# Attention and mixture layer: softmax reciprocals by way of device memory, normalisations on another engine, in a new order

**Profile.** One profiled execution on the slowest core, in us unless ns is written; L12 is line 12 of the kernel. 1 busy time (PEld: TensorE's weight loads), 2 busy tenths in 40 slices (PEclk: granted clock), 3 DMA queues, 4 the chain that ended last, 5 costly groups with the idle time before them and its releaser, 6 DMA issues.

```text
span 1229.2 us, 25101 instructions
## 1 busy us (share of the span) xinstructions
PE 1119.0 (91%) x9242; PEld 718.3 (58%) x9242; DVE 895.1 (73%) x2275; ACT 859.3 (70%) x1793; POOL 813.1 (66%) x728
## 2 busy tenths in 40 slices
PE   3789999989899998989999899899989999899997
PEld 2465566556565565745657566565566556575565
DVE  6667487875768767787677966788487866878557
ACT  2478776587756877568775787758876687757871
POOL 3485875586756767657675688657695668576760
PEclk9999999999899999989999999999999999999998
DMA  5211201021111120111110111001111011111100
GB/s 161 60 35 36 65 35 32 18 79 43 40 31 39 57 60 32 32 49 48 57 39 18 56 59 57 23 35 48 49 57 31 29 54 41 48 40 39 49 14 10
DMA packets 40934, 55.46 MB, mean 45 GB/s; under 512 B 7398, under 2 KB 18920, under 8 KB 40812
## 3 DMA queue, kind: packets, MB, share of 16 engines
q1 hardware_dynamic: 37340, 50.90, 13.3%
q10 hardware_dynamic: 3472, 2.95, 0.8%
HBM read 5.60 MB, written 2.10 MB: 6 GB/s over the span
## 4 chain that ended last, share of the span: by engine, by line
PE 64%; DVE 17%; ACT 10%; issue 4%; POOL 2%; DMA 1%; SPq 1%; ACTq 1%; DVEq 0%; POOLq 0%
PE work L1707 9%; PE work L1734 8%; PE work L1722 8%; DVE fnmax L1467 7%; PE work L1629 6%; PE work L1784 6%; PE work L1631 5%; PE work L1630 5%; PE work L1750 4%; ACT fpt L1298 4%; PE work L1759 4%; PE work L1774 3%; ACT pn L1340 3%; DVE work L1589 2%; PE work L1742 2%
## 5 line engine op out<-in xcount | busy, mean ns | idle before, releaser
L1467 DVE TENSOR_REDUCE fnmax<-work 128x2 f32<-128x1024 f32 x256 | 301.9, 1218 | 68.4 <-PE work L1759 67.9
L1201 POOL TENSOR_TENSOR raw<-raw,cos_t 128x512 f32<-128x512 f32 x128 | 164.1, 1282 | 251.5 <-DMA swapped<-raw 233.9
L1340 ACT ACTIVATE pn<-work,nmax 128x512 f32<-128x512 f32 (+3 forms) x512 | 264.5, 533 | 89.3 <-DVE nmax L1589 86.8
L1298 ACT ACTIVATE fpt<-work 128x1024 f32<-128x1024 f32 x256 | 252.6, 1029 | 65.1 <-PE work L1774 58.9
L1589 DVE CUSTOM_DVE_ANT_0 work<-work,causal 128x512 f32<-128x512 f32 (+3 forms) x512 | 236.3, 519 | 81.1 <-PE work L1707 80.9
L1722 PE MATMUL work<-consts,pn 128*128 128x128 f32 x1280 | 173.1, 279 | 6.6 <-DVE fnmax L1467 3.5
L1205 POOL TENSOR_TENSOR raw<-raw,swapped 128x512 f32<-128x512 f32 x128 | 163.8, 1280 | 10.0
L1722 PEld LDWEIGHTS work<-consts,pn 128*128 128x128 f32 x1280 | 143.4, 142 | 40.4 <-DVE fnmax L1467 8.3
L1202 POOL TENSOR_TENSOR swapped<-swapped,sin_t 128x512 f32<-128x512 f32 x128 | 166.0, 1297 | 0.0
L1216 POOL TENSOR_TENSOR qk_l<-raw,qk_h 128x512 fp32r<-128x512 f32 x128 | 162.9, 1280 | 2.7
L1352 ACT COPY pt<-work 128x1024 f32<-128x1024 f32 x128 | 129.2, 1020 | 36.8 <-PE work L1722 36.2
(11 more groups left out here) (155 smaller groups left out, 1939.8 us busy)
## 6 DMA issues: line engine op xcount, KB each, us to landing
swapped<-raw SPq DMA_DIRECT2D x256, 128.0 KB, 2.0
fqs<-fqn SPq DMA_DIRECT2D x96, 128.0 KB, 2.7
x_in<-in_L_attn_x_dram SPq DMA_DIRECT2D x8, 256.0 KB, 4.2
out_dram<-x_in SPq DMA_DIRECT2D x7, 256.0 KB, 2.5
fpt<-in_L_attn_W_qkv_dram ACTq DMA_DIRECT2D x3, 512.0 KB, 6.0
pt<-in_L_ffn_We_dram ACTq DMA_DIRECT2D x1, 512.0 KB, 9.6
wout<-in_L_attn_W_out_dram ACTq DMA_DIRECT2D x1, 512.0 KB, 12.4
out_dram<-x_in SPq DMA_DIRECT2D x2, 128.0 KB, 1.8
```

What stands on the lines that cost most here:

```text
L1201: nc.gpsimd.tensor_tensor(raw[:, n % 3], raw[:, n % 3], cos_t[:], ALU.mult)
L1298: nc.scalar.activation(fpt[:, ((b * G + g) * T + i) % FP, 2 * r:2 * r + 2].rearrange("p h n -> p (h n)"), bank_of(("fst", b, g, i), 2 * r, 2),
L1340: ins = nc.scalar.activation(pn[:, h, PN_AT[j]:PN_AT[j] + n], bank_of(("sc", b, c, unit), h)[:, at:at + n], ACT.Exp, scale=-1.0, bias=nmax ...
L1467: nc.vector.tensor_reduce(fnmax[:, j, 2 * r:2 * r + 2, 0:1], bank_of(("fsm", b, g, j), 2 * r, 2).rearrange("p (f n) -> p f n", f=2), AX.X, ...
```

**Timings so far.**

- median of 3 runs: 1239.34 us (1231.85 to 1239.82)
- profiled execution: 1231.06 us, span 1229.2 us
- granted TensorE clock: 0.986 of full speed
- PE (TensorE matmul) busy: 1119.0 us, 91%
- DVE (VectorE) busy: 895.1 us, 73%
- ACT (ScalarE) busy: 859.3 us, 70%
- POOL (GpSimd) busy: 813.1 us, 66%

**Computes.**

```python
xn = layernorm(x)                                   # 8 x 512 x 128, float32
# branch 1: causal attention, 16 heads of 64, rotary q and k
scores  = where(tril, rotary(q) @ rotary(k).T / 8, -1e9)
weights = softmax(scores)                           # e / sum(e)
y1      = (weights @ v).reshape(8, 512, 1024) @ W_out
# branch 2: attention with 16 heads of 8, then 2 of 8 experts
x2      = xn + layernorm(attention(xn) @ Wo + bo) * g1 + be1
moe     = sum over the top 2 experts of prob * (x2 @ We[e] + bexp[e])
y2      = x2 + layernorm(moe) * g2 + be2
out     = x + y1 + y2
```

**Modification.**

`fan`, `rT` and `rb` are gone. `inv` now takes the reciprocals into a tile of 32 columns and turns it on VectorE in blocks of 32 by 32. `lput` (SyncE's queue) stores it to a buffer in device memory, `lget` loads it back into `l_wide`, each row spread over the 64 partitions of its head. The three normalisations `xn`, `nm1`, `nm2` go from VectorE to ScalarE, as one activation a tile with scale 1/sigma and bias -mean/sigma; VectorE makes -mean and GpSimd multiplies it by 1/sigma. All lists (`PLACE`) and banks (`PSUM`) are laid out anew; some small tiles are packed together.

```diff
 ENGINE = {
-    "PE": (..., "tq", "pv", "rT", "ao"),
-    "ACT": (..., "raw", "vc", "exp", "tpe", "fan", "rb"),
-    "DVE": (..., "ln", "xn", ..., "ln1", "nm1", ..., "ln2", "nm2", "max", "tqe", "inv", "div", "yadd"),
-    "SP": ("swap", "fdup", "store", "load"),
+    "PE": (..., "tq", "pv", "ao"),
+    "ACT": (..., "raw", "vc", "xn", "nm1", "nm2", "exp", "tpe"),
+    "DVE": (..., "ln", ..., "ln1", ..., "ln2", "max", "tqe", "inv", "div", "yadd"),
+    "SP": ("swap", "lput", "lget", "fdup", "store", "load"),
...
-        l_sum = sb("l_sum", [P, 2, T, 2])
-        l_inv = sb("l_inv", [P, T, 2])
+        l_sum = sb("l_sum", [P, 2, 2, T])
+        l_inv = sb("l_inv", [P, STRIP])
+        shift = sb("shift", [P, 3, T])
+        l_turned = nc.dram_tensor("l_turned", [2, STRIP, P], F32, kind="Internal").ap()
...
# SyncE
+                elif kind == "lput":
+                    c = x_[2]
+                    wait(sp, after("inv", b, c))
+                    wait(sp, landed("lget", *ring(2, b, c, NC)))
+                    sp.dma_start(l_turned[c % 2].rearrange("c (a r) -> a c r", a=QUADS), l_inv[:]).then_inc(lput_done[c % 2], 16)
+                elif kind == "lget":
+                    c = x_[2]
+                    wait(sp, landed("lput", b, c))
+                    wait(sp, after("div", *ring(1, b, c, NC)))
+                    for h in range(2):
+                        sp.dma_start(l_wide[h * DH:(h + 1) * DH], l_turned[c % 2, h * T:(h + 1) * T].rearrange("(a c) n -> a (c n)", a=1)
+                                     .broadcast_to([DH, S])).then_inc(lget_done[c % 2], 16)
# GpSimd, rs0, rs1, rs2
-                    nc.gpsimd.tensor_tensor(rstd[:, n], spread[:, n], power[:], ALU.pow).then_inc(done[kind], 1)
+                    nc.gpsimd.tensor_tensor(rstd[:, n], spread[:, n], power, ALU.pow).then_inc(pool_link, 1)
+                    links += 1
+                    pool.wait_ge(pool_link, links)
+                    nc.gpsimd.tensor_tensor(shift[:, n], shift[:, n], rstd[:, n], ALU.mult).then_inc(done[kind], 1)
# ScalarE, xn, nm1, nm2
+                for t in range(T):
+                    ins = nc.scalar.activation(dst(t), src(t), ACT.Identity, scale=rstd[:, n, t:t + 1], bias=shift[:, n, t:t + 1])
-                elif kind == "fan":
-                    c = x_[2]
-                    wait(act, after("inv", b, c))
-                    wait(act, after("div", *ring(1, b, c, NC)))
-                    nc.scalar.copy(l_wide[:].rearrange("p (t h n) -> p t h n", t=T, h=2),
-                                   l_inv[:].unsqueeze(3).broadcast_to([P, T, 2, DH])).then_inc(done["fan"], 1)
-                elif kind == "rb":
-                    c = x_[2]
-                    wait(act, after("rT", b, c))
-                    nc.scalar.copy(l_wide[:], bank_of(("rT", b, c))).then_inc(done["rb"], 1)
# VectorE
+                nc.vector.tensor_scalar(shift[:, n].unsqueeze(2), moments[:, n, :, 0:1], -1.0, None, ALU.mult)
-                for t in range(T):
-                    ins = nc.vector.tensor_scalar(dst(t), src(t), moments[:, n, t, 0:1], rstd[:, n, t:t + 1],
-                                                  ALU.subtract, ALU.mult)
                 elif kind == "inv":
                     c = x_[2]
                     wait(dve, *(after("exp", b, c, unit, h) for unit in range(3) for h in range(2)))
-                    wait(dve, after("fan", *ring(1, b, c, NC)))
-                    nc.vector.reciprocal(l_inv[:], l_sum[:, c % 2]).then_inc(done["inv"], 1)
+                    wait(dve, landed("lput", *ring(1, b, c, NC)))
+                    nc.vector.reciprocal(l_inv[:, 0:2 * T], l_sum[:, c % 2].rearrange("p h t -> p (h t)")).then_inc(dve_link, 1)
+                    dve.wait_ge(dve_link, link())
+                    nc.vector.transpose(l_inv[:], l_inv[:]).then_inc(done["inv"], 1)
                 elif kind == "div":
-                    wait(dve, after("rb", b, c))
+                    wait(dve, landed("lget", b, c))
                     wait(dve, after("pv", b, c))
# TensorE
-                elif kind == "rT":
-                    c = x_[2]
-                    wait(pe, after("fan", b, c))
-                    for t in range(T):
-                        ins = nc.tensor.transpose(psum[:, tile(t)], l_wide[:, tile(t)], ident)
-                    ins.then_inc(done["rT"], 1)
```

More of the change, by code:

```diff
@@ L60 @@
         [0],
[L61 to L67, removed]
+        [85],
+        [221],
+        [368],
+        [512],
+        [656],
+        [802],
+        [947],
+    ],
+    "fqk": [
+        [1],
+        [94],
+        [237],
+        [383],
+        [528],
+        [673],
+        [817],
+        [963],
     ],
     "tt": [
-        [4],
-    ],
-    "proj": [
[8 rows of a table removed]
+        [5],
     ],
@@ L84 @@
     ],
[L85 to L93, removed]
+    "proj": [
[8 rows of a table added]
+    ],
+    "fsm": [
[8 rows of a table added]
     ],
     "fv": [
[L96 to L105, removed]
[8 rows of a table removed]
+        [10],
+        [131],
+        [273],
+        [424],
+        [565],
+        [709],
+        [859],
+        [1000],
     ],
     "fmT": [
[L116 to L123, removed]
+        [13, 30, 62, 90],
+        [141, 170, 207, 234],
+        [289, 313, 349, 382],
+        [435, 453, 493, 526],
+        [578, 603, 640, 672],
+        [720, 743, 789, 814],
+        [868, 893, 932, 961],
+        [1014, 1040, 1078, 1105],
@@ new lines @@
+        [163, 164, 167, 180, 196, 197, 199, 203, 205, 225, 226, 228, 242, 246, 248, 254, 255, 262, 276, 277, 278, 286, 287,
+         288],
+        [308, 309, 312, 325, 341, 342, 344, 348, 350, 370, 371, 372, 390, 391, 394, 399, 400, 407, 420, 421, 422, 431, 432,
+         433],
+        [454, 455, 458, 470, 486, 487, 489, 494, 495, 515, 516, 517, 532, 536, 537, 545, 546, 552, 566, 567, 568, 576, 577,
+         579],
+        [598, 599, 602, 615, 631, 633, 634, 638, 641, 660, 661, 663, 677, 680, 683, 689, 690, 697, 710, 711, 712, 721, 722,
+         724],
@@ new lines @@
+        [744, 745, 748, 760, 776, 777, 779, 783, 784, 805, 806, 807, 823, 825, 826, 835, 836, 839, 855, 856, 857, 866, 867,
+         870],
+        [888, 889, 892, 905, 921, 922, 924, 928, 931, 950, 951, 952, 968, 972, 973, 976, 981, 983, 1001, 1002, 1003, 1011,
+         1012, 1013],
+        [1033, 1034, 1037, 1050, 1066, 1067, 1069, 1073, 1075, 1094, 1095, 1096, 1111, 1114, 1116, 1123, 1124, 1130, 1139,
+         1140, 1142, 1147, 1148, 1149],
+    ],
+    "v": [
+        [31, 34, 40, 45],
+        [171, 173, 179, 189],
+        [316, 318, 324, 333],
+        [461, 463, 469, 479],
+        [606, 608, 614, 624],
+        [751, 753, 759, 769],
+        [896, 898, 904, 914],
+        [1039, 1043, 1049, 1059],
@@ L211 @@
+        [193, 223, 245, 268],
+        [338, 367, 392, 415],
+        [484, 513, 535, 558],
+        [629, 658, 681, 713],
+        [773, 803, 828, 853],
+        [918, 948, 970, 999],
+        [1063, 1090, 1115, 1135],
     ],
     "pv": [
[8 rows of a table removed]
[8 rows of a table added]
     ],
     "ao": [
-        [117, 190],
-        [269, 343],
-        [422, 496],
-        [575, 649],
-        [728, 802],
-        [881, 955],
-        [1035, 1108],
-        [1186, 1225],
+        [113, 182],
+        [257, 327],
+        [402, 472],
+        [547, 617],
@@ L231 @@
+        [692, 762],
+        [837, 907],
+        [982, 1052],
+        [1126, 1161],
     ],
     "cT": [
-        [156],
-        [307],
-        [462],
-        [614],
-        [768],
-        [921],
-        [1073],
-        [1201],
+        [149],
+        [296],
+        [437],
+        [582],
+        [725],
+        [872],
+        [1019],
+        [1138],
     ],
     "wo": [
-        [162],
-        [316],
-        [468],
-        [621],
-        [775],
-        [927],
-        [1082],
@@ L250 @@
-        [1205],
+        [155],
+        [300],
+        [445],
+        [590],
+        [735],
+        [880],
+        [1027],
+        [1141],
     ],
     "x2T": [
-        [177],
-        [331],
-        [482],
-        [636],
-        [789],
-        [941],
-        [1094],
-        [1213],
+        [168],
+        [315],
+        [459],
+        [605],
+        [749],
+        [895],
+        [1038],
+        [1151],
     ],
     "gate": [
-        [182],
-        [335],
-        [488],
@@ L266 @@
-        [641],
-        [794],
-        [947],
-        [1100],
-        [1216],
+        [174],
+        [319],
+        [464],
+        [609],
+        [754],
+        [899],
+        [1044],
+        [1153],
     ],
     "moe": [
-        [191, 196, 197, 199],
-        [344, 349, 350, 352],
-        [497, 502, 503, 505],
-        [650, 654, 656, 658],
-        [803, 807, 809, 811],
-        [956, 960, 961, 964],
-        [1109, 1114, 1115, 1117],
-        [1218, 1220, 1222, 1224],
-    ],
-    "smh": [
-        [2],
+        [183, 187, 188, 190],
@@ L284 @@
+        [329, 331, 334, 335],
```

(583 more changed lines are left out.)

194 lines of the change are left out of this document (47 added, 147 removed), and 471 rows, old and new, of tables (PLACE, PSUM).

**Predicted.** The prediction took TensorE to bound the kernel where the change acts: 1239.3 less 41 us of transposes gives 1198, perhaps 5 less for freed ScalarE and VectorE, about 4 more for the end and GpSimd hop: 1197 us, range 1176 to 1224.

**Outcome.** The edit saved 2.8% of the run time.

The changed kernel took 1198.93 us (median of 4 runs, 1196.63 to 1206.38) against 1235.59 us for the kernel before in the same comparison (4 runs, 1229.04 to 1239.82). The ratio is 0.9718, with a 95% interval of 0.965 to 0.9787: faster by 2.8%. The profiled execution of the changed kernel took 1206.38 us, the slowest of its four, so its page shows less than the median gain.

The account below looks back on a forecast made before the run.

Parts of the forecast that it names:

- Less 41 us, since TensorE bounds the kernel: On TensorE: removing 256 transposes of the widened reciprocals saves their full busy time, 41.1 us, taking 1239.3 to 1198 us.
- The relief of ScalarE and VectorE may save 5 more: Across the kernel: shares of busy time freed on ScalarE and VectorE may save 5 us beyond TensorE's removed work.
- What the normalisations cost VectorE: On VectorE: moving normalisations away frees 20.3 us for the 32 of `xn`, perhaps as much again for the other 64.
- The trip by device memory is hidden, but for about 4 us at the end: On SyncE's queue: store and reload need 4 to 6 us of a pair's 19, exposed about 4 us at the last pair.
- The strongest way to the other side: SyncE's in-order queue: waiting reloads delay swaps, 0.8 us per head pair, twice over; 1245 us or more; slower by over 1%: 0.05.
- The hop over GpSimd before each normalisation: Before each normalisation on ScalarE: a step over GpSimd that, together with the end, costs about 4 us.

**Why the time was foretold and the reasons only in part.**

The forecast was 1197 us with a range of 1176 to 1224; the kernel took 1198.93 us. One of its terms was right only under a condition that it did not name, and another was sized far too small. That the time came within 2 us is in part luck: the forecast took 42 us off 1239.34 us, and the measured gain is 36.7 us off 1235.59 us.

**The main cause.** The kernel gained 36.7 us because TensorE lost 256 transposes (41.1 us of its busy time) and *at the same time* the lists were laid out anew and ScalarE and VectorE relieved, so that TensorE could use what came free. Both sides of that were measured. With the transposes put back into the changed kernel it took 1233.69 us, ratio to the kernel before 0.9995: without the removed work there is no gain. With the transposes merely taken out of the kernel before, its lists untouched, it took 1238.87 us, ratio 1.0029: without the rest there is none either. Where a kernel lost the gain without getting work back on TensorE, TensorE waited instead (us, one profiled execution each; the waits are those before matmuls, by the engine whose result ended them):

| kernel | median time | TensorE not busy | waits for VectorE | waits for ScalarE |
|---|---|---|---|---|
| before | 1235.59 | 110.2 | 54.8 | 34.4 |
| changed | 1198.93 | 102.9 | 43.3 | 44.0 |
| changed, transposes put back | 1233.69 | 102.5 | 45.3 | 41.4 |
| before, transposes taken out | 1238.87 | 132.6 | 68.7 | 41.6 |
| both parts of the change in the old order | 1247.44 | 139.5 | 47.1 | 70.5 |
| changed, normalisations back on VectorE | 1237.46 | 136.7 | 75.4 | 38.3 |
| changed, 38 us of copies added on ScalarE | 1217.80 | 123.0 | 44.6 | 62.7 |
| changed, 76 us of copies added on ScalarE | 1240.88 | 135.4 | 43.5 | 75.8 |

**"Less 41 us, since TensorE bounds the kernel."** This is the step that failed: it holds only where the other engines' results reach TensorE in time, a condition that the forecast did not name. It took a busy share of 93% in a stretch (139.61 of 150 us) as proof that work taken from TensorE shortens the kernel by as much. In the changed kernel the step holds nearly in full: 41.5 us of transposes put back cost 35 us. In the old lists it does not hold at all: there the same work taken away brought nothing, and TensorE waited 22.4 us longer, mostly for VectorE. No figure that the forecast read tells the two cases apart. The busy share was 91% in both kernels, and TensorE's share of the chain that ended last was 64% before and 66% after. Also the 41.1 us did not show in TensorE's total: in the profiled execution it fell by 17.7 us, as the granted clock was 0.961 against 0.986 (busy time multiplied by the clock fell by 45 us).

**The order.** The forecast did not weigh it at all. Both parts of the change in the old order took 1247.44 us, ratio 1.0133, against 1198.93 us in the new order, with every engine busy as long as there within 3 us. The steps that the change adds were placed in the old lists by us, from the old trace, so part of those 48 us may be that placing. The kernel with the transposes alone taken out has no placed step and gains nothing either, but it keeps ScalarE's and VectorE's old work, so it does not clear up that doubt.

**"The relief of ScalarE and VectorE may save 5 more."** Mis-sized, and it was not even an addition but a condition. In the new order, the normalisations back on VectorE (44 us of its time) gave 1237.46 us, 38 us lost. With 76 us of copies added on ScalarE it took 1240.88 us, 42 us lost, and with half of them 1217.8 us, 19 us lost. Against the kernel before in each one's own comparison these losses, with the 35 us of the transposes, are 34, 36, 38 and 18 us. The loads are not all the old ones: VectorE's was 909.8 us (895.1 before), ScalarE's 899.2 us with all the added copies and 863.9 us with half (859.3 before). So ScalarE's old load costs about half of the gain. The prices do not add, 35 + 38 + 19 is two and a half times the gain: TensorE, VectorE and ScalarE each hold a part of it, and work added to any of the three takes it back. In the order of before, moving the normalisations alone gave 1241.82 us, ratio 1.0057; ScalarE keeps its copies as well there and is busy 894.2 us, and TensorE's waits for it rose from 34.4 to 58.3 us.

**What the normalisations cost VectorE.** The forecast priced them from busy time. The trace of the kernel before has a better price at one place: from 538 to 547 us eight of them stand in a row in the chain that ended last, and TensorE waits for the end. VectorE's lines with TensorE's wait behind them, and then GpSimd's, in that stretch (start us, us):

```profile
538.31 4.21 DVE L1395 TENSOR_SCALAR branch<-branch,moments,rstd 128x128 f32<-128x128 f32 x4
542.44 0.68 DVE L1474 TENSOR_TENSOR fqm<-work,fqs 128x512 fp32r<-128x512 f32 x1
543.04 3.89 DVE L1395 TENSOR_SCALAR xn<-x_in,moments,rstd 128x128 f32<-128x128 f32 x4
546.85 0.19 DVE L1606 RECIPROCAL l_inv<-l_sum 128x8 f32<-128x8 f32 x1
546.96 0.63 DVE L1612 TENSOR_TENSOR u<-work,l_wide 128x512 f32<-128x512 f32 x1
...
547.65 0.80 PE L1759 MATMUL work<-fqs 32*128 32x512 f32 x4 [2.90 <-DVE u L1612]
```

```profile
538.55 1.28 POOL L1202 TENSOR_TENSOR swapped<-swapped,sin_t 128x512 f32<-128x512 f32 x1
539.91 1.28 POOL L1205 TENSOR_TENSOR raw<-raw,swapped 128x512 f32<-128x512 f32 x1
541.15 1.28 POOL L1216 TENSOR_TENSOR qk_l<-raw,qk_h 128x512 fp32r<-128x512 f32 x1
...
543.95 1.30 POOL L1226 TENSOR_TENSOR branch<-branch,affine 128x512 f32<-128x512 f32 x1
545.32 1.26 POOL L1234 TENSOR_TENSOR x_in<-branch,x_in 128x512 f32<-128x512 f32 x1
```

Four tiles took 4.21 us here, where the median of one is 0.338 us. Such pile-ups left VectorE's list with the change.

**"The trip by device memory is hidden, but for about 4 us at the end."** Right in size: without it the changed kernel took 1194.38 us, 4.6 us less, within the noise of both. Wrong in place: the last 30 us of the chain have no reload in them, and the division's waits for it, 9.6 us in 9 waits, lie along the way. The strongest way to the other side, swaps held back behind the reload, did not come in any size: the queue waited for its own stores 35 times, 44.6 us in all and at most 2.0 us at once, and GpSimd's wait for swaps rose by 6.1 us in all. The price that the forecast set on it does not come out either: 0.8 us in each of 64 pairs is 51 us, or 102 if it is lost twice, so 1248 or 1299 us and not 1245.

**"The hop over GpSimd before each normalisation" (in the 4 us added).** ScalarE waited 19.5 us in 7 waits for GpSimd's product; what this cost of the kernel's time was not measured by itself.

**What stays open.** How much of the gain the new order gives and how much the relief of ScalarE and VectorE is not separated, since the steps that the change adds were placed in the old lists only once, from the old trace. Which engine's list carries the new order was not tried. Nor is it known whether ScalarE's price is that of its time or of the later arrival of the projections.

**What to carry to other kernels.**

A busy share over 90% says that an engine's work may be the limit, not that it is the only one: with TensorE busy 91% of the span, the removed transposes were worth nothing in the kernel before and nearly their full time in the changed one. So before pricing removed work in full, take the work out with nothing else moved, and compare the time in which the engine is *not* busy. If that rises by what the busy time fell (110.2 to 132.6 us here), the work does not count until the other engines' steps reach it sooner, by a new order, by less work on them, or by both. The Trainium skill, Perfetto Trace Analysis, section Optimization Strategy, says to look for the gaps on the engine that is being optimized and for the semaphore that ends each; this case agrees: summed by the engine that ended them, TensorE's gaps before matmuls were 43.3 us for VectorE in the changed kernel and 75.4 us with the normalisations back there, and 44.0 us for ScalarE and 75.8 us with 76 us of copies added there.

**What the runs showed of the hardware.**

VectorE's normalisation of a tile in SBUF took 306 to 1455 ns for the same 128 columns in the kernel before, while the one that reads its tile from PSUM took 397 to 409 ns; 17 of the 64 took over 1 us. The groups (min/median/max ns):

```profile
L1395 DVE TENSOR_SCALAR xn<-x_in,moments,rstd x32: 306/342/1455, 10.8 to 981.0; 128x128 f32<-128x128 f32 x32
L1395 DVE TENSOR_SCALAR branch<-work,moments,rstd x32: 397/400/409, 192.1 to 1193.9; 128x128 f32<-128x128 f32 x32
```

Each of these 17 ended 82 to 87 ns after the end of a GpSimd operation of 1.26 to 1.30 us, one to one in the stretch shown above. The 34 tiles in SBUF that met no GpSimd operation took 331 to 344 ns. The Trainium skill, SBUF — State Buffer, section SBUF: two separate sides, says that VectorE and GpSimd share a pair of ports under an exclusive lock, which a VectorE operation in a two-port mode has to wait for; the trace agrees, in where those over 1 us end and in the PSUM-fed ones: four of them met a GpSimd operation and took 399 to 403 ns. On ScalarE the tiles in SBUF took 477 to 564 ns: slower than VectorE's median, but steady.

TensorE's clock can fall in the steady part of the kernel too. In the changed kernel, in a stretch in which TensorE was busy 2.64 of 4 us and after the wait of 1.36 us that ended at 505.18, a matmul of 512 columns takes 0.63 us in place of 0.39, and the granted clock of the next 4 us is 0.61, so between its two levels of 1.2 and 2.4 GHz (matmuls, then stretches with busy times and clock):

```profile
503.43 0.39 PE L1632 MATMUL work<-xt_l,wqkv_h 128*128 128x512 f32 x1
505.18 0.51 PE L1754 MATMUL work<-fqs 32*128 32x512 f32 x4 [1.36 <-DVE branch L1554]
505.62 0.78 PE L1630 MATMUL work<-we_h,ct_h 128*128 128x512 f32 x1
506.19 0.63 PE L1631 MATMUL work<-we_h,ct_l 128*128 128x512 f32 x1
...
509.37 0.39 PE L1631 MATMUL work<-we_h,ct_l 128*128 128x512 f32 x1
```

```profile
502.00:506.00 4.00, 2.64 (x15) 1.31 (x14) 2.72 (x3) 2.14 (x3) 3.81 (x4) 0.96 0.09 32
506.00:510.00 4.00, 4.00 (x12) 3.16 (x12) 2.75 (x3) 1.80 (x5) 2.71 (x3) 0.61 0.09 33
```

The mean clock differs from run to run, and some of the spread of one kernel goes with it: among the runs of the kernel before, the one at a mean clock of 0.989 took 1230.6 us and the one at 0.957 took 1245.31 us.
